# Graph attention with layer norm on eight cores: other groups and loads, levels laid inside the loop, the root on ScalarE, and the last sums in halves

**Profiler page.** The page is one execution under the profiler, slowest core; times in us unless marked ns, Lnnn a source line. Parts: engine busy times, 40 slices in busy tenths (PEclk is TensorE's granted clock), DMA queues, the critical chain, the costliest instruction groups (busy, mean ns, idle before and its releaser), DMA issues.

```text
span 79.2 us, 749 instructions; the slowest of 8 cores (78.3 to 79.2 us)
## 1 busy us (share of the span) xinstructions
PE 57.6 (73%) x205; PEld 19.8 (25%) x205; DVE 55.4 (70%) x116; ACT 40.3 (51%) x79; POOL 5.5 (7%) x15
## 2 busy tenths in 40 slices
PE   3999701578995589979898799999697995960000
PEld 1432000334431113413232334432121420320000
DVE  3051897900999129998299999789999999208840
ACT  3302000926999974396744296776386737620100
POOL 4030750000000000000000000000000000000050
PEclk9999999999999999999999999999999999999655
DMA  0898999899999999910000000000000000000001
GB/s 0 222 182 142 224 168 112 152 195 187 200 180 118 136 180 217 164 20 8 4 0 0 0 0 0 0 0 0 0 0 0 0 0 0 0 0 0 0 0 66
DMA packets 1891, 5.70 MB, mean 72 GB/s; under 512 B 288, under 2 KB 672, under 8 KB 1888
## 3 DMA queue, kind: packets, MB, share of 16 engines
q0 software_dynamic: 864, 4.19, 32.4%
q1 hardware_dynamic: 944, 1.34, 7.7%
q10 hardware_dynamic: 80, 0.13, 0.5%
HBM read 9.73 MB, written 0.13 MB: 124 GB/s over the span
## 4 chain that ended last, share of the span: by engine, by line
issue 82%; DMA 8%; POOL 3%; POOLq 2%; SPq 1%; DVE 1%; DVEq 0%
DMA ent<-ent_rows 8%; POOL adj L253 3%; POOLq L72 2%; SPq L233 1%; SPq L231 1%; DVE y_out L432 1%; DVEq L431 0%
## 5 line engine op out<-in xcount | busy, mean ns | idle before, releaser
L589 PE MATMUL numer<-prob,ent 128*65 128x512 f32 x64 | 31.6, 602 | 5.6 <-ACT prob L480 5.4
L480 ACT ACTIVATE prob<-z,s_bias 128x512 f32<-128x512 f32 x32 | 22.0, 719 | 12.7 <-DVE z L384 12.7
L384 DVE SCALAR_TENSOR_TENSOR z<-s_row,s_kink,m_wall 128x512 f32<-128x512 f32 x32 | 22.6, 745 | 0.3
L589 PEld LDWEIGHTS numer<-prob,ent 128*65 128x65 f32 x64 | 7.4, 136 | 20.0 <-ACT prob L480 14.9
L440 ACT ACTIVATE thermo<-steps_row,s_next 128x128 bf16<-128x128 bf16 x28 | 8.4, 392 | 5.9 <-DVE s_next L354 5.9
L305 DVE TENSOR_TENSOR m_wall<-m_row,wall 128x2048 bf16<-128x2048 bf16 (+1 forms) x10 | 10.1, 1006 | 0.1
L547 PE MATMUL absent<-wall,thermo 128*128 128x512 bf16 x32 | 8.8, 411 | 1.2 <-DVE wall L286 1.2
L298 DVE TENSOR_TENSOR m_row<-s1p,low_row 128x512 bf16<-128x512 f32 x4 | 2.8, 689 | 8.8 <-ACT low_row L453 7.0
L506 PE MATMUL turned<-ent,ones 128*128 128x512 f32 x8 | 6.7, 983 | 0.0
L257 POOL TENSOR_TENSOR rstd<-var,half 128x4 f32<-128x4 f32 x1 | 1.1, 1142 | 64.4 <-DVE var L427 64.4
L286 DVE TENSOR_SCALAR wall<-adj 128x3072 bf16<-128x3072 bf16 (+1 forms) x6 | 5.2, 864 | 0.0
(11 more groups left out here) (73 smaller groups left out, 38.3 us busy)
## 6 DMA issues: line engine op xcount, KB each, us to landing
adj<-adj_t POOLq DMA_DIRECT2D x4, 768.0 KB, 19.2
adj<-adj_t POOLq DMA_DIRECT2D x2, 512.0 KB, 10.1
ent<-ent_rows SPq DMA_DIRECT2D x2, 325.0 KB, 6.7
ent<-ent_rows SPq DMA_DIRECT2D x1, 260.0 KB, 3.5
ent<-ent_rows SPq DMA_DIRECT2D x1, 130.0 KB, 7.0
xt<-x_t ACTq DMA_DIRECT2D x1, 128.0 KB, 2.8
xr<-x_rows SPq DMA_DIRECT2D x1, 128.0 KB, 9.8
out<-y_out SPq DMA_DIRECT2D x1, 128.0 KB, 1.7
```

What stands on the lines that cost most here:

```text
L384: nc.vector.scalar_tensor_tensor(out=z[:, t % ZR, :], in0=s1_row[:, :], scalar=s2_kink[:, t:t + 1], in1=m_wall[:, t % YR, :], op0=ALU.max, ...
L480: nc.scalar.activation(prob[:, t, :], z[:, t % ZR, :], ACT.Exp, bias=s2_bias[:, t:t + 1]).then_inc(prob_made, 1)
L589: mm = nc.tensor.matmul(numer[g % 2][0:FE, :], ent[:, t, :], prob[:, t, :], start=t == START[g], stop=t == START[g + 1] - 1)
```

**Timings so far.**

| what | value |
|---|---|
| time, median of 3 runs | 81.29 us (81.19 to 81.32) |
| the profiled execution's own time | 81.17 us |
| its span on the slowest core | 79.2 us |
| busy: PE, DVE, ACT, POOL | 57.6, 55.4, 40.3, 5.5 us |
| `z` on DVE (L384), 32 instructions | 22.6 us, mean 745 ns |
| `m_wall` on DVE (L305): of 4 tiles, of 2 tiles | 1218 ns, 689 ns |
| `wall` on DVE (L286): of 6 tiles, of 4 tiles | 953 ns, 685 ns |
| `prob` on ACT (L480), 32 instructions | 22.0 us, mean 719 ns |
| sums on PE (L589), 64 instructions | 31.6 us |
| `thermo` on ACT (L440), 28 instructions | 8.4 us |
| entity sums on PE (L506), 8 instructions | 6.7 us |
| DVE idle at `acc` (L325) | 4.4 us in 2 waits, the longest 3.6 us |

**Task.**

```python
Wh = item_embs @ W                      # items 4096 x 64, W 64 x 64
We = entity_embs @ W
scores = (Wh @ a1)[:, None] + (We @ a2)[None, :]
e = jnp.where(scores > 0, scores, 0.2 * scores)
e = jnp.where(adj > 0, e, -9e15)        # adj 4096 x 4096, int32, about 2 ones in a row
attention = jax.nn.softmax(e, axis=1)
h = elu(attention @ entity_embs + item_embs)
out = layernorm(x + h)                  # item_embs is x; eps 1e-5
```

**Patch.** The groups become 4, 4, 8 and 16 tiles (from 4, 6, 10, 12), the loads 4, 4, 4, 4, 8, 8, and the slots, at which walls, counts, level rows and maxima stand in the loop, move with them. The second group's walls, count, sign and reach are made ahead of the loop. ScalarE lays the levels of eight tiles before the first sign, of four more before the loop, and of the other sixteen between the exponentials. Two of the three later entity sums go ahead of the first count. Instead of GpSimd's power of -0.5, ScalarE takes a square root with the epsilon as its bias, behind a root of a spare cell that nobody reads, and VectorE takes the reciprocal. The last group's sums are copied, transposed (into two PSUM banks) and added in two halves.

```diff
-GROUPS = (4, 6, 10, 12)
-LOADS = (4, 6, 4, 6, 6, 6)
+GROUPS = (4, 4, 8, 16)
+LOADS = (4, 4, 4, 4, 8, 8)
+CHUNKS = (2, 2, 2, 2, 2, 2, 4, 2, 2, 4, 4, 2, 2)
-WALL_SLOT = (-1, 0, 4, 6, 11, 13)
-LEV_SLOT = (0, 2, 8, 15)
-MAX_SLOT = (0, 4, 10, 19)
-REACH_SLOT = (-1, -1, 4, 12)
+WALL_SLOT = (-1, -1, 1, 4, 9, 12)
+LEV_SLOT = (0, 0, 6, 14)
+MAX_SLOT = (0, 3, 8, 15)
+REACH_SLOT = (-1, -1, 1, 12)
+THERMO_SLOT = (-3, -3, -3, -3, -3, -3, -3, -3, -2, -2, -2, -2, 0, 1, 2, 3, 4, 5, 6, 7, 8, 8, 9, 9, 10, 10, 11, 11)
-CHUNKS = (2, 2, 2, 4, 2, 4, 4, 4, 4, 4)
...
# GpSimd
-            pool.wait_ge(var_made, 1)
-            pool.wait_ge(half_made, 1)
-            nc.gpsimd.tensor_tensor(rstd[:, :], var[:, :], half[:, :], ALU.pow).then_inc(rstd_made, 1)
...
# VectorE
-            for v in range(NL):
-                if WALL_SLOT[v] < 0:
-                    build_walls(v)
+            build_walls(0)
             total_reach(0)
...
+            build_walls(1)
+            total_reach(1)
...
-            take_sums(G - 1)
-
-            dve.wait_ge(acc_made, G)
+            for n, bank in enumerate((turned, lev)):
+                part = slice(n * CH // 2, (n + 1) * CH // 2)
+                dve.wait_ge(last_turned, n + 1)
+                dve.wait_ge(scaled_made, G)
+                nc.vector.tensor_tensor(acc[:, part, :], bank[:, 0:CH // 2 * FE].rearrange("p (c f) -> p c f", f=FE),
+                                        scaled[:, part, :], ALU.add).then_inc(last_made, 1)
+
+            dve.wait_ge(last_made, 2)
...
-            nc.vector.tensor_scalar(var[:, :].unsqueeze(2), moments[:, :, 1:2], EPS, None, ALU.add).then_inc(var_made, 1)
             nc.vector.tensor_tensor(centered[:, :, :], y[:, :, :], moments[:, :, 0:1].to_broadcast([P, CH, F]),
                                     ALU.subtract).then_inc(centered_made, 1)
+            dve.wait_ge(spread_made, 1)
+            nc.vector.reciprocal(rstd[:, :], spread[:, :]).then_inc(rstd_made, 1)
...
# ScalarE
-            for t in range(START[1], START[2]):
-                lay_levels(t)
+            for n, at in enumerate(THERMO_SLOT):
+                if at == -3:
+                    lay_levels(OWN + n)
             find_reached(0)
             act.wait_ge(lows_made, 2)
             make_low(0)
-            for t in range(START[2], TILES):
-                lay_levels(t)
+            find_reached(1)
+            for n, at in enumerate(THERMO_SLOT):
+                if at == -2:
+                    lay_levels(OWN + n)
...
+                if t == 0:
+                    make_low(1)
+                for n, at in enumerate(THERMO_SLOT):
+                    if at == t:
+                        lay_levels(OWN + n)
...
-            copy_sums(G - 1)
+            act.wait_ge(sums_made, G)
+            act.wait_ge(sums_turned, G - 1)
+            for n in range(2):
+                part = slice(n * N_I // 2, (n + 1) * N_I // 2)
+                nc.scalar.copy(numer_sb[:, part], numer[(G - 1) % 2][0:FE, part]).then_inc(sums_copied, 1)
 
             act.wait_ge(h_made, CH)
             nc.scalar.activation(eh[:, :, :], h[:, :, :], ACT.Exp).then_inc(eh_made, 1)
+            act.wait_ge(consts_made, 5)
+            nc.scalar.activation(idle[:, :], eps[:, :], ACT.Sqrt)
+            act.wait_ge(moments_made, CH)
+            nc.scalar.activation(spread[:, :].unsqueeze(2), moments[:, :, 1:2], ACT.Sqrt, bias=eps[:, :]).then_inc(spread_made, 1)
...
# TensorE
             add_entities(0)
+            add_entities(1)
             pe.wait_ge(end_made, 1)
             pe.wait_ge(ident_bf_made, 1)
             nc.tensor.matmul(lev[:, 0:P], end[:, 0:1].to_broadcast([P, P]), ident_bf[:, :], start=True, stop=True).then_inc(end_spread, 1)
+            add_entities(2)
...
             count_all(0)
-            for v in range(NL):
-                if WALL_SLOT[v] < 0:
-                    count_levels(v)
+            count_levels(0)
             count_all(1)
             level_row(0)
-            for n in range(1, TILES // PER):
-                add_entities(n)
+            count_levels(1)
+            add_entities(3)
...
-            turn_sums(G - 1)
+            pe.wait_ge(acc_made, G - 1)
+            pe.wait_ge(low_row_made, G)
+            for n, bank in enumerate((turned, lev)):
+                pe.wait_ge(sums_copied, G + n)
+                for c in range(CH // 2):
+                    at = n * CH // 2 + c
+                    mm = nc.tensor.transpose(bank[:, c * FE:(c + 1) * FE], numer_sb[:, at * P:(at + 1) * P], ident[0:FE, 0:FE])
+                mm.then_inc(last_turned, 1)
```

More of the change, by code:

```diff
@@ L118, in gat_layernorm @@
         steps_row = sb("steps_row", [P, LEVELS], BF16)
-        half = sb("half", [P, CH], F32)
+        eps = sb("eps", [P, 1], F32)
+        idle = sb("idle", [P, 1], F32)
         s2 = sb("s2", [P, TILES], F32)
@@ L146, in gat_layernorm @@
         moments = sb("moments", [P, CH, 2], F32)
-        var = sb("var", [P, CH], F32)
+        spread = sb("spread", [P, CH], F32)
         rstd = sb("rstd", [P, CH], F32)
@@ L162, in gat_layernorm @@
         steps_made = sem("steps_made")
-        half_made = sem("half_made")
         consts_made = sem("consts_made")
@@ L218, in gat_layernorm @@
         moments_made = sem("moments_made")
-        var_made = sem("var_made")
+        spread_made = sem("spread_made")
+        last_turned = sem("last_turned")
+        last_made = sem("last_made")
         rstd_made = sem("rstd_made")
@@ L247, in _ @@
                            allow_small_or_imprecise_dtypes=True).then_inc(steps_made, 1)
-            nc.gpsimd.memset(half[:, :], -0.5).then_inc(half_made, 1)
             pool.wait_ge(ent_loaded[0], 16)
@@ L264, in _ @@
             nc.vector.memset(ones[:, :], 1.0).then_inc(consts_made, 1)
+            nc.vector.memset(eps[:, :], EPS).then_inc(consts_made, 1)
             dve.wait_ge(ident_made, 1)
@@ L389, in _ @@
                         build_walls(v)
-                        if v in LAST_LOAD[1:]:
+                        if v in LAST_LOAD[2:]:
                             total_reach(LAST_LOAD.index(v))
@@ L483, in _ @@
                     nc.scalar.activation(x_less[:, :, :], xr[:, :, :], ACT.Copy, bias=-1.0).then_inc(x_less_made, 1)
+                if t == 0:
[3 more added lines that the diff above has]
+                        lay_levels(OWN + n)
                 for g in range(1, G):
-                    if t == count_slot(LAST_LOAD[g]):
+                    if g >= 2 and t == count_slot(LAST_LOAD[g]):
                         find_reached(g)
```

**Outcome.** New time over old: 0.9589, so faster.

| | before | changed |
|---|---|---|
| time, median | 81.27 us (81.19 to 81.32) | 77.81 us (77.73 to 78.33) |
| ratio | | 0.9589, 95% interval 0.9546 to 0.9632 |
| the profiled execution's own time, its span | 81.17, 79.2 us | 77.76, 75.7 us |
| spans of the eight cores | 78.3 to 79.2 us | 73.5 to 75.7 us |

The changed kernel is 3.46 us faster. A time is the median of all executions of a kernel; a ratio leaves out those in which the cores of one die were over 1% longer at a lower granted clock or which took over 1.5% more than the fastest, and where a kernel had such, "(X without those)" behind its time is the median of the others.

The account below looks back on a forecast made before the run. The prediction took VectorE to set the loop's pace, with stalls at the group maxima. From 81.29 us it took 0.9 for the loop, 0.9 for the power and 0.2 for the copy: 79.3 us, range 77.6 to 81.2.

Parts of the forecast that it names:

- The first exponential near 23 us: Start of the loop: the first probability was expected near 23 us instead of 25.90, with sixteen ScalarE level instructions moved behind it.
- no wait at the second maximum: In the loop, VectorE's stall of 3.11 us before the second group was expected to vanish.
- The wait at the third maximum shrinking to 0.9 us: In the loop, VectorE's stall of 1.79 us before the third group was expected to shrink to an estimated 0.9 us.
- From the first maximum to the end of the last wall: Loop up to its last wall, which was expected to be ready near 42.5 us instead of 47.08.
- some 1 us stays: Loop after the last wall: of 4.6 us gained before, some 1 us remains; last z ends near 67 us, not 67.9.
- The tail of 1.1 us: After the last z: 0.9 us from replacing GpSimd's power and another 0.2 us from halving the copy.
- The root in place of the power: Tail: root and reciprocal cost VectorE about 0.4 us, power and variance 1.5 us; claimed gain 0.9 us.
- The copy in halves: Tail: halving the 0.58 us copy of the last sums was expected to save another 0.2 us.
- The strongest other way: Loop: TensorE lags, last count begins 3 us behind its wall, VectorE waits 6 us; kernel 82.0 us; slower overall 0.13.
- The table load: Tail: the load for ScalarE's root was expected to hide behind the statistics.

**Why the prediction was right in sign and range, and too small.**

**The main cause.** The kernel fell from 81.27 to 77.81 us mainly because the second group's bound (its `m_row`, here called its maximum) is ready before VectorE asks for it, which removes a stall of 3.11 us, and because the tail, from the last z to `y_out`, is 1.28 us shorter. The loop did not keep all of the 3.11 us. The last maximum now waits 3.01 us, where it did not wait before; against that an addition to `acc` lost its wait of 0.81 us, the third maximum's wait fell by 0.14 us, and 0.6 us of wall building moved into time in which VectorE waited anyway, ahead of the first maximum. From the first maximum to the last z the loop so takes 46.47 us instead of 48.19.

Two moves are needed for the bound to be early, each shown by undoing it. With all of ScalarE's level instructions (`thermo`) back ahead of the first exponential, the stall returned with 4.39 us and the kernel took 84.0 us, 6.2 more than with them spread. With two entity sums (`turned` from `ent`) put back between the first group's level row and the second's, it returned with up to 2.01 us and the kernel took 80.22 us. The first costs more than the whole gain, since it also delayed TensorE: idle for 4.40 us, it then ran its first two sums in 1.97 us instead of 1.05 (granted clock 0.50 instead of 1.00 from 28 to 32 us), counted the fourth load 2.7 us after its wall was built (0.1 us in the changed kernel), and the third maximum waited 3.25 us. A third move, the second load's wall and count ahead of the loop, was not undone by itself; its share is read from the timelines alone.

**The new groups are not the cause.** With the old groups and loads in the otherwise changed kernel, the time was 77.72 us. The new groups alone in the kernel before made it 86.1 us. In the changed kernel they pay and gain about the same: their last group of 16 tiles makes the last maximum wait 3.01 us (none with the old ones), while their second load of 4 tiles instead of 6 lands in time for the first maximum, where VectorE otherwise waited 2.5 to 4.1 us for it and TensorE then lagged.

**The prediction's steps, in order.**

- The first exponential near 23 us and no wait at the second maximum: right, 22.16 us (25.90 before) and none. Of these 3.7 us, 0.53 us lie in the head, ahead of the moved instructions.
- The wait at the third maximum shrinking to 0.9 us: wrong, it was 1.65, hardly less than the 1.79 before. VectorE had 0.6 us more work to hide the chain from its wall to its bound (a wall addition), but the chain grew from 3.84 to 4.30 us. TensorE had counted by 28.94 us, and ScalarE took the sign (`reached`) only at 30.07, behind an exponential and one of the levels that now lie in the loop. Before, it did so 0.1 us after the count. With the new groups but all levels ahead of the loop, in the kernel before, the sign came 0.47 us after the count and the wait was 1.36 us, so the place of the levels is part of it, by an estimated 0.3 us (1.65 less 1.36). The sign in the kernel before, and ScalarE's timeline in the changed kernel:

```profile
37.05 0.69 ACT L446 ACTIVATE reached<-absent,reach_col 128x512 bf16<-128x512 f32 x1 [0.26 <-PE absent L547]
```

```profile
29.14 0.72 ACT L488 ACTIVATE prob<-z,s_bias 128x512 f32<-128x512 f32 x1 [0.56 <-DVE z L383]
29.77 0.38 ACT L445 ACTIVATE thermo<-steps_row,s_next 128x128 bf16<-128x128 bf16 x1
30.07 0.67 ACT L451 ACTIVATE reached<-absent,reach_col 128x512 bf16<-128x512 f32 x1
```

- From the first maximum to the end of the last wall, 22.8 us expected and 22.6 measured (27.4 before). Right only in the sum: besides the third stall, 0.75 us too short, VectorE's work in that stretch was taken as 0.6 us less and fell by 1.5 us (22.47 to 20.99). One z fewer lies ahead of that wall, which is 0.66 us. The forecast's own terms (stalls of 3.1 and 0.9 us, 0.7 us of walls, less 0.4 us of additions) make 4.3 us and not the 4.6 that it went on with; that the sum came out near is in part luck.
- After the last wall, most of this was forecast to be given back, "some 1 us stays": this is the step that failed by size. The forecast added 3.6 us there (a wait of 3.4 us at the last maximum, a z of 0.7, additions of 0.35, less an old wait of 0.8). The timelines have 20.82 and 23.83 us from the end of that wall to the end of the last z, 3.0 more: the wait is 3.01 us, and the smaller additions cost 0.15. The loop so gained 1.72 us where 0.9 was forecast.
- The tail of 1.1 us: right in size. The root in place of the power gave back 0.87 us (1.53 to 0.66 from the end of the moments to the start of `y_out`) where 0.9 was forecast, though the forecast's terms, 1.5 us for the old way less 0.4 for the new, make 1.1: the new way takes 0.66 us, and no term of the forecast has that. The copy in halves gave 0.21 us (1.57 to 1.36 from the copy's start to the end of the last addition) where 0.2 was forecast. With the old tail put back the stretch behind the last z grew by 1.08 us on all cores. Another 0.2 us was not forecast: the last wall addition has two tiles instead of four, so TensorE, at 0.86 us a tile against 0.66 us of a z, has less to catch up; with four tiles in it that stretch was 0.19 us longer.
- The forecast kept the head as it was. In the profiled execution the levels' thresholds (`s_next`) of the slowest core came 0.53 us sooner. That need not be the change's: in the changed kernel and the four experiments that have its head the latest core has them at 13.2 to 13.9 us, and before at 13.73 us. So 0.46 of the 3.46 us have no cause that these runs show.
- The strongest other way, TensorE starting the last count 3 us behind the wall, did not come: the count starts at 41.88 us, 0.06 us after the wall. It did come for the fourth load once the levels were put ahead, with 2.7 us.

**The table load** was forecast to hide behind VectorE's statistics, and did: it takes 1.28 us between the ELU's exponential and the root, and it and the spare root are over 0.08 us before the moments are there. The Trainium skill, in "ScalarE: Activation LUTs", section "What ACT_TABLE_LOAD costs", gives about 1283 ns for the load and about 1380 ns of drain with every switch. The load agrees with the trace; the drain does not show here: the exponential ends at 70.89 us, the load runs from 70.91 to 72.19, and the next activation starts at 72.20. Had the switch taken that page's 2.66 us, the spare root would have ended at an estimated 73.77 us and y_out would have started some 0.4 us later than with the power.

**What to carry to other kernels.**

When several engines feed one bound, find what stands in program order ahead of it on each engine, and move everything that is not needed by then behind it; here sixteen small activations and four matmuls that nobody yet waited for would hold up VectorE. An engine left idle by such a move can lose twice: after 4.40 us without work TensorE ran its next matmuls at half its pace. Give a regrouping credit only from a run that has it alone or lacks it alone: here it was neutral in the new order and harmful in the old one. Then look for the stall that comes in place of the one removed: here 3.01 us at the last bound for 3.11 at the second. A large last group leaves little work between its last input and its bound; a smaller early load is worth having when the first bound stands behind it in program order.

**What the runs showed of the hardware that was not expected.**

- TensorE's pace in the head differs by core within one execution. Five of the eight cores of the changed kernel ran the first count of four matmuls in 1.04 us, three in 1.89; their starts lie 0.22 or 0.43 us apart at 512 columns each, the pace of 2.4 and of 1.2 GHz. The first maximum then came 4.92 to 5.14 or 5.98 to 6.04 us behind the thresholds (`s_next`). Core 0 and core 7:

```profile
13.73 1.04 PE L570 MATMUL absent<-wall,thermo 128*128 128x512 bf16 x4 [0.42 <-DVE wall L285]
```

```profile
14.82 1.89 PE L570 MATMUL absent<-wall,thermo 128*128 128x512 bf16 x4 [0.41 <-DVE wall L285]
```

- The granted clock of that stretch (14 to 16 us) reads 1.00 on both cores, so the column alone does not tell the two paces apart there, and the length of a group of matmuls does. With all levels ahead of the first exponential the column did show it: 0.50 to 0.80 on the eight cores from 28 to 32 us, behind 4.40 to 5.11 us of idle time.
- What went before: with the two moved entity sums ahead of the first count, 17 of 32 cores in four kernels ran it at full pace, with one further matmul 7 of 8; with the sums behind it, none of 24 in three kernels. The time did not follow, as it is the slowest core's, and in each of the five kernels with the sums ahead but one (six tiles in the second load) that core had the half pace. What lifts one core and not another stays open. The Trainium skill, in "TensorE: Matmul & The Clock Gate", section "What's actually happening", says that one and the same kernel shows a different number of matmuls at 1.2 GHz from run to run; here it differs between the cores of one execution.
- GpSimd's power of 128x4 values takes 1.07 to 1.14 us; ScalarE's root of the same takes 0.30 and VectorE's reciprocal 0.17 us.
